# A hybrid layer on 8 cores: pass two in another order, weights cast on chip, most queries made inside the attention

### What is the reference?

```python
h = layernorm(x)                                   # x: 4 x 8192 x 1024
delta_in, Bs, Cs, residual = split(h @ W_proj.T, 4)
delta = softplus(delta_in @ W_delta.T + b_delta)
dA = exp(delta * A1) * B1;  dB = cumsum(delta * B1, axis=1)
uC = sum(h * Cs, axis=1);   Csum = sum(Cs, axis=1)
x = x + dA * uC + dB * Csum + residual * D
x = x + layernorm(x) @ (W + lora).T + b            # lora = up_aux @ (lora_up @ (lora_down @ down_aux))
h = layernorm(x)
q, k, v = h @ Wq.T + bq, h @ Wk.T + bk, h @ Wv.T + bv
x = x + softmax(q @ k.T / 32) @ v
x = x + layernorm(x) @ (W + lora).T + b
```

### What does the change do?

The weights of pass one no longer come by casting DMAs: 48 pieces of 512 KB are loaded in fp32 into three buffers and GpSimd casts each. The small low-rank products are moved behind the first tiles. In pass two GpSimd waits for u1b before it begins a tile's work, DVE takes the two small operations of the third mean behind u1b, and ScalarE squares x2 first, then normalizes the next x, and only then finishes the third normalization. The normalized rows are stored sorted by half, so that a core's own query tiles are whole tiles, and the chunks of keys are taken in the order 0, 2, 1, 3. The first keys and two groups of queries are asked for in the last steps of pass two. Only two groups of queries are multiplied before the attention; the other six go, four eighths of a group to a step, into the first 12 steps of the attention. The key biases (kap) are made one query tile at a time inside it, too. KT is laid out by key tile.

```diff
+CHUNK = (0, 2, 1, 3)
+
+
+def chunk_piece(r, q):
+
+    if r == 0:
+        return q - 14 if 14 <= q < 30 else None
     a, b = q * 10 // 16, (q + 1) * 10 // 16
     return a if b > a and a < 16 else None
...
+    stage_at = z1.at
+    zone2 = stage_at + 16384
 
     z2 = Arena(nc, zone2)
+    WrT = z2.new("WrT", [128, 8, 1024], BF16)
...
+    st = Arena(nc, stage_at)
+    stg = [st.new(f"stg{p}", [128, 1024], F32) for p in range(3)]
...
+    KT = [ch[p].new(f"KT{p}", [128, 16, 8, 128], BF16) for p in range(2)]
...
+                if i == 1:
+                    tensor_lora_down(t)
+                if i == 3:
+                    tensor_lora_up(t)
...
+                for m in range(8):
+                    tensor_lora_block(t, m)
...
-                t.wait_ge(wfold_ld, 64)
+                t.wait_ge(stg_p, 16)
...
+        for v in range(16):
+            if v >= 4:
+                t.wait_ge(q_cp, v - 3)
+            queries(t, v, Mq[v % 4][:, :])
+
+    def queries(t, v, ps):
+
+        j, e = v // 8, v % 8
+        if e == 0:
+            t.wait_ge(xqT_ld[j % 2], 64 * (j // 2 + 1))
+        for k in range(8):
+            ins = t.matmul(ps, M[:, k, e * 128:(e + 1) * 128], xqT[j % 2][:, k, :], start=(k == 0), stop=(k == 7))
+        ins.then_inc(q_mm, 1)
...
+                                   KT[r % 2][:, 4 * b:4 * b + 4, c, :], start=(c == 0), stop=(c == 7))
...
+            if 0 <= n < 12:
+                for v in range(16 + 4 * n, 20 + 4 * n):
+                    if v < 18:
+                        t.wait_ge(q_cp, 16)
+                    else:
+                        t.wait_ge(q_cp, v - 1)
+                    queries(t, v, EP[:, (v % 2) * 512:(v % 2) * 512 + 512])
...
+                for m in (1, 3, 5, 7):
+                    v.wait_ge(lora_mm, 3 + m)
+                    v.tensor_copy(W_eff[:, m, :], LoB[:, :]).then_inc(lora_v, 1)
...
+        v.wait_ge(stg_p, 48)
...
+        def mean3(i):
+
+            m = mv3[i % 2]
             v.wait_ge(x2_v, i + 1)
             v.scalar_tensor_tensor(m[:, 4:5], m[:, 0:1], -1.0 / 1048576.0, m[:, 0:1], ALU.mult,
...
+            if n >= 1:
+                mean3(n - 1)
+            if 0 <= n + 3 < NT:
                 scaled(n + 3)
...
+        def key_bias(q):
+
+            landed(v, xo_ld, q)
+            if q > 0:
+                v.wait_ge(kq_v, q)
+            v.scalar_tensor_tensor(junk2[:, :], xo[q % 2][:, :], ISQ, c2b[:, :], ALU.mult, ALU.mult,
+                                   accum_out=kap[:, q:q + 1]).then_inc(kq_v, 1)
+            v.wait_ge(kq_v, q + 1)
+            v.tensor_scalar_add(kap[:, q:q + 1], kap[:, q:q + 1], dotb[:, 9:10]).then_inc(kap_v, 1)
+
+        def queries_out(u):
+            j, e = u // 8, u % 8
+            v.wait_ge(q_mm, u + 1)
+            if e == 0:
+                landed(v, q_st, j - 2)
+            v.tensor_scalar_add(qo[j % 2][:, :, e, :], EP[:, (u % 2) * 512:(u % 2) * 512 + 512],
+                                c_col[:, e:e + 1]).then_inc(q_cp, 1)
...
             if n + 2 < NS:
                 maxima(n + 2, 1)
                 bias(n + 2)
+            if 0 <= n < 12:
+                for u in range(16 + 4 * n, 20 + 4 * n):
+                    queries_out(u)
+            if n + 3 < NQ:
+                key_bias(n + 3)
...
 
         for n in range(-6, NT + 1):
             if n >= 1:
+                square3(n - 1)
+            if n + 6 < NT:
+                normal1(n + 6)
+            if n >= 1:
                 rstd3(n - 1)
                 normal3(n - 1)
             if 0 <= n + 3 < NT:
                 decay(n + 3)
-            if n + 6 < NT:
-                normal1(n + 6)
...
+        def ask(u):
+            src = (wp0_d, wdT_d, wcT_d, wcN_d, wT_d, wrT_d)[u // 8]
+            k = u % 8
+            if u >= 3:
+                g.wait_ge(stg_p, u - 2)
+            g.dma_start(out=stg[u % 3][:, :], in_=src[k * 128:(k + 1) * 128, :]).then_inc(stg_ld[u % 3], 16)
+
+        def take(u):
+            k = u % 8
+            if u == 16:
+                g.wait_ge(lora_mm, 10)
+            if u == 32:
+                g.wait_ge(lora_cp, 6)
+                g.wait_ge(lora_v, 4)
+                g.wait_ge(cf_ld, 16)
+            landed(g, stg_ld, u)
+            st = stg[u % 3]
+            if u < 32:
+                g.tensor_copy((Wp0, WdT, WcT, WcN)[u // 8][:, k, :], st[:, :]).then_inc(stg_p, 1)
+            elif u < 40:
+                g.tensor_add(W_eff[:, k, :], W_eff[:, k, :], st[:, :]).then_inc(stg_p, 1)
+            else:
+                g.tensor_scalar_mul(WrT[:, k, :], st[:, :], Dcol).then_inc(stg_p, 1)
+
         g.wait_ge(xn1_s, 2)
-        for k in (0, 4):
-            g.dma_start(out=Wp0[:, k:k + 4, :], in_=rows_of(wp0_d, k, k + 4)).then_inc(wfold_ld, 16)
-        g.wait_ge(xn1_s, 8)
-        for k in (0, 4):
-            g.dma_start(out=WdT[:, k:k + 4, :], in_=rows_of(wdT_d, k, k + 4)).then_inc(wfold_ld, 16)
-        g.wait_ge(lora_mm, 10)
-        for j, (w, w_d, k) in enumerate(((WcT, wcT_d, 0), (WcT, wcT_d, 4), (WcN, wcN_d, 0), (WcN, wcN_d, 4))):
-            g.wait_ge(xn1_s, 18 + 4 * j)
-            g.dma_start(out=w[:, k:k + 4, :], in_=rows_of(w_d, k, k + 4)).then_inc(wc_ld, 16)
-        g.wait_ge(cf_ld, 16)
-        g.wait_ge(lora_cp, 10)
-
...
                     g.wait_ge(uc_mm, 1)
                     g.wait_ge(row_ld, 80)
+                g.wait_ge(u1_v, n + 4)
                 decay_in(n + 3)
             if 0 <= n + 1 < NT:
-                if n + 3 < NT:
-                    g.wait_ge(u1_v, n + 4)
                 x1_bias(n + 1)
             if n + 3 < NT:
                 decay_out(n + 3)
...
     def gpsimd_queries(g):
         for p in range(2):
-            g.wait_ge(xn3_st[p], 16 * NT // 2)
+            g.wait_ge(xn3_st[p], 32 * NT // 2)
+        for j in range(16):
+            load_v(g, 0, j)
         g.wait_ge(c_done, 1)
         g.wait_ge(c2_done, 1)
-        for j in range(8):
-            if j >= 2:
-                g.wait_ge(kq_v, 4 * (j - 1))
-            for h in range(2):
-                g.dma_start(out=xg[j % 2][64 * h:64 * h + 64, :, :],
-                            in_=sc_xn3[8 * j + h:8 * j + 8:2, 0:64, :].rearrange("a p c -> p a c")
-                            ).then_inc(xg_ld[j % 2], 16)
-            load_v(g, 0, 2 * j)
-            load_v(g, 0, 2 * j + 1)
-            if j >= 1:
-                g.wait_ge(q_cp, 8 * j)
-                g.dma_start(out=sc_qT[4 * j - 4:4 * j, :, :].rearrange("a p c -> p a c"),
-                            in_=qo[(j - 1) % 2][:, :, :, :]).then_inc(q_st[(j - 1) % 2], 16)
+        load_xo(g, 0)
+        load_xo(g, 1)
+        store_q(g, 0)
         load_qT(g, 0)
         load_qT(g, 1)
         load_qT(g, 2)
-        g.wait_ge(q_cp, 64)
-        g.dma_start(out=sc_qT[28:32, :, :].rearrange("a p c -> p a c"),
-                    in_=qo[1][:, :, :, :]).then_inc(q_st[1], 16)
-        g.wait_ge(kap_v, 1)
+        store_q(g, 1)
         g.dma_start(out=bv_bc[:, :], in_=rows_d[4:5, :].to_broadcast([128, 1024])).then_inc(bv_ld, 16)
 
     def gpsimd_attention(g):
...
-                y.dma_start(out=sc_xn3[i, :, :], in_=xn3b[i % 2][:, :]).then_inc(xn3_st[i % 2], 16)
+                for h in range(2):
+                    y.dma_start(out=sc_xn3[32 * h + i // 2, 64 * (i % 2):64 * (i % 2) + 64, :],
+                                in_=xn3b[i % 2][64 * h:64 * h + 64, :]).then_inc(xn3_st[i % 2], 16)
             if 0 <= n + 2 < NT:
                 flip2(n + 2)
 
+            if n == NT - 2:
+                y.wait_ge(y_mm, NT)
+                y.wait_ge(t_p, NT)
+                for p in range(2):
+                    y.wait_ge(xn3_st[p], 32 * 16)
+                flip_queries(y, 0)
+            for j in {NT - 2: range(0, 4), NT - 1: range(4, 10), NT: range(10, 16)}.get(n, ()):
+                flip_keys(y, 0, j)
+            if n == NT:
+                flip_queries(y, 1)
+
     def flip_keys(y, c, j):
-        y.dma_start_transpose(out=KT[c % 2][:, :, j * 128:(j + 1) * 128],
-                              in_=sc_xn3[16 * c + j, :, :]).then_inc(KT_ld[c % 2], 16)
+        y.dma_start_transpose(out=KT[c % 2][:, j, :, :],
+                              in_=sc_xn3[16 * CHUNK[c] + j, :, :]).then_inc(KT_ld[c % 2], 16)
+
+    def flip_queries(y, j):
+        if j >= 2:
+            y.wait_ge(q_mm, 8 * (j - 1))
...
+            if n in (2, 4, 6, 8):
+                flip_queries(y, n // 2 + 3)
```

More of the change, by code:

```diff
@@ L99, in build @@
     mv1 = base.new("mv1", [128, NT, 2], F32)
+    over_mv1 = Arena(nc, base.at - NT * 8)
     r1 = base.new("r1", [128, NT], F32)
@@ L112, in build @@
     dotb = base.new("dotb", [128, 10], F32)
-    kap = base.new("kap", [128, NQ], F32)
-    nb = [base.new(f"nb{p}", [128, NQ], F32) for p in range(2)]
-    l_run = base.new("l_run", [128, NQ], F32)
+    kap = over_mv1.new("kap", [128, NQ], F32)
+    nb = [over_mv1.new(f"nb{p}", [128, NQ], F32) for p in range(2)]
+    l_run = over_mv1.new("l_run", [128, NQ], F32)
```

(136 more changed lines are left out.)

41 lines of the change are left out of this document (2 added, 39 removed).

### Where does the old version spend its time?

How to read it: one execution, slowest core, us unless ns; L and a number is a source line. 1 busy time by engine, 2 the same in 40 slices (tenths; PEclk the granted TensorE clock), 3 DMA queues, 4 the chain that set the end, 5 groups by cost and what they waited for, 6 DMA issues and landing times.

```text
span 3319.8 us, 42892 instructions; the slowest of 8 cores (3293.0 to 3319.8 us)
## 1 busy us (share of the span) xinstructions
PE 3110.8 (94%) x14378; PEld 1387.2 (42%) x14378; DVE 1656.2 (50%) x2165; ACT 1101.8 (33%) x1708; POOL 1174.6 (35%) x897
## 2 busy tenths in 40 slices
PE   6898999999999557999999999999999999999997
PEld 2344434444444223444444444444444444444443
DVE  4447999999996121333333333333333345556553
ACT  4444777777776122111111111111111111111111
POOL 0145878777775110110101111111111154444443
PEclk9999999999999778999999999999999999999999
DMA  8963666555553995555546777667777576665563
GB/s 201 261 223 78 143 142 149 134 123 131 129 127 80 134 186 118 112 121 122 121 102 139 160 160 152 147 146 159 152 160 154 139 166 140 140 141 140 141 137 105
DMA packets 672585, 474.18 MB, mean 143 GB/s; under 512 B 584154, under 2 KB 584410, under 8 KB 672368
## 3 DMA queue, kind: packets, MB, share of 16 engines
q1 hardware_dynamic: 605168, 246.18, 38.3%
q0 software_dynamic: 67200, 225.26, 25.4%
HBM read 234.66 MB, written 109.05 MB: 104 GB/s over the span
## 4 chain that ended last, share of the span: by engine, by line
PE 79%; DVE 9%; issue 5%; SPq 3%; DMA 3%; ACT 1%; DVEq 0%; POOL 0%; ACTq 0%; POOLq 0%
PE PS L589 27%; PE PV L604 27%; PE EP L304 7%; PE PY L497 6%; SPq L1362 3%; PE G L340 2%; PE Mq L573 2%; DVE dl L796 2%; DVE g L762 2%; DVE x L770 2%; PE PF L304 2%; PE PZ L304 2%; DMA xqT<-sc_xn 1%; DMA xr<-x 1%; DVE bst L638 1%
## 5 line engine op out<-in xcount | busy, mean ns | idle before, releaser
L589 PE MATMUL PS<-KT,qT 128*128 128x512 bf16 x4096 | 908.3, 380 | 8.9 <-ACT P L1102 8.9
L604 PE MATMUL PV<-V,PT 128*128 128x512 bf16 x4096 | 904.9, 379 | 0.0
L589 PEld LDWEIGHTS PS<-KT,qT 128*128 128x128 bf16 x4096 | 401.8, 98 | 494.9 <-issue 14.3
L604 PEld LDWEIGHTS PV<-V,PT 128*128 128x128 bf16 x4096 | 400.5, 98 | 483.5
L853 DVE TENSOR_REDUCE mxs<-PS 128x1 f32<-128x1024 f32 x256 | 313.5, 1225 | 534.1 <-PE PS L589 534.1
L1252 POOL DMA_DIRECT2D sc_z<-zs x96 | 51.7, 539 | 1178.0 <-PE PS L589 1092.8
L1102 ACT ACTIVATE P<-PS,nb 128x2048 bf16<-128x2048 f32 x128 | 249.9, 1953 | 371.8 <-DVE nb L866 371.6
L1097 ACT ACTIVATE al<-nb,nb 128x1 f32<-128x1 f32 x96 | 28.3, 295 | 894.7 <-DVE nb L869 894.7
L304 PE MATMUL PZ<-W_dd,xnT 128*128 128x512 bf16 x1024 | 233.1, 381 | 5.6 <-DVE Cs L786 5.6
L497 PE MATMUL PY<-WrT,xnT 128*128 128x512 bf16 x1024 | 233.1, 381 | 0.0
L304 PE MATMUL PF<-W_eff,xn2T 128*128 128x512 bf16 x1024 | 231.5, 379 | 0.0
(11 more groups left out here) (163 smaller groups left out, 3373.4 us busy)
## 6 DMA issues: line engine op xcount, KB each, us to landing
xr<-x SPq DMA_DIRECT2D x128, 512.0 KB, 4.6
sc_z<-zs POOLq DMA_DIRECT2D x96, 512.0 KB, 5.3
zl<-sc_z POOLq DMA_DIRECT2D x96, 512.0 KB, 6.0
qT<-sc_qT POOLq DMA_DIRECT2D x128, 256.0 KB, 5.2
sc_x<-x SPq DMA_DIRECT2D x64, 256.0 KB, 3.2
sc_xn<-xn3b SPq DMA_DIRECT2D x64, 256.0 KB, 4.7
V<-sc_xn POOLq DMA_DIRECT2D x64, 256.0 KB, 10.0
x2l<-sc_x POOLq DMA_DIRECT2D x32, 512.0 KB, 5.5
```

The costliest lines, as they stand in the source:

```text
L589: ins = t.matmul(PS[:, b * 512:(b + 1) * 512], qT[m % 3][:, c, :], KT[r % 2][:, c, b * 512:(b + 1) * 512], start=(c == 0), stop=(c == 7))
L604: ins = t.matmul(PV[:, h * 512:(h + 1) * 512], PT[n % 2][:, j, :], V[r % 2][:, j, h * 512:(h + 1) * 512], start=(j == 0), stop=(j == 15))
```

### How long did it take before?

| | before |
|---|---|
| median of 3 runs | 3318.08 us (3311.86 to 3483.39) |
| profiled execution: time | 3321.58 us |
| its span on the slowest core | 3319.8 us (cores 3293.0 to 3319.8) |
| mean granted TensorE clock by core | 0.982 to 0.986 |
| TensorE (PE) busy | 3110.8 us, 94% |
| VectorE (DVE) busy | 1656.2 us, 50% |
| ScalarE (ACT) busy | 1101.8 us, 33% |
| GpSimd (POOL) busy | 1174.6 us, 35% |
| PE busy, 0 to 100 us | 91.7 us |
| PE busy, 420 to 700 us (pass two) | 262.6 of 280 us |
| DVE busy, the same stretch | 260.2 us |
| POOL busy, the same stretch | 221.3 us |
| PE busy, 1100 to 1150 us (query stage) | 16.3 of 50 us, clock 0.66 |
| PE busy, 1250 to 3200 us (mostly attention) | 1928.6 of 1950 us |

### Faster or slower?

The edit saved 3.3% of the run time.

The kernel after takes 3207.54 us (median of 4 runs, 3205.26 us the lowest) against 3320.1 us for the kernel before beside it: a ratio of 0.9667, 95% interval 0.965 to 0.9684, or 112.6 us less.

The account below looks back on a forecast made before the run. Transposing DMA was taken to bound the queries, and PE pass two once GpSimd waits for u1b. Savings of 50, 45 and 5 us less 6 given back: 3318 - 94 = 3224 us, 8 times in 10 between 3175 and 3272.

Parts of the forecast that it names:

- Pass two: 45 us forecast: Pass two: a tile goes from 12.25 to 11.5 us over some 60 tiles, saving 45 us.
- once GpSimd waits for it, u1b should shrink, and PE sets the pace: Pass two: u1b, 2.74 us on average beside GpSimd's ea, shrinks towards 1.2 us; PE then limits the tile.
- Queries: 50 us forecast: Between pass two and the attention: of 83 us of waits for xqT some 30 remain, saving 50 us.
- only two groups are left ahead of the attention: Query stage: eight groups become two, with sixteen keys; half the transposed bytes; the six others move into steps limited by PE.
- a part that the forecast had named too: Query stage: the transposes for keys and queries are partly asked for during pass two; no size of its own.
- at the slow price: Attention: the six moved groups only move, as about 92 us of the same matmuls.
- The waits for xqT, 83.3 us: Between pass two and the attention: the query products are 122.6 us of work with 83.3 us of waiting for xqT.
- the 30 forecast: Query stage: some 30 us of the 83 us of waits for xqT expected to remain.
- Pass one: 5 us forecast: Start of pass one: later low-rank products save perhaps 5 to 10 us, of which 5 is counted.
- GpSimd's 48 casts of the weights: Pass one: 48 casts of 2.1 to 2.8 us, with issues about 150 of 250 us, off the path if loads keep up.
- the way to a slower kernel that had been named: Staged loads hold pass one's end back some 80 us, pass two stays at 12.25 us a tile: about 3350 us.
- Given back in the twelve attention steps that took in the moved matmuls: 6 us forecast: Attention: DVE and DMA work in the twelve fuller steps costs 6 us.

### Why was the prediction right in its sum and wrong in two of its reasons?

The kernel got 112.6 us faster (3207.54 us against 3320.1); 94 us had been forecast, 3224 us with a range of 3175 to 3272. In the median of the eight cores the gain is 102.9 us, and it has two main causes. About half is pass two, 54.7 us, because no DVE operation with both inputs in SBUF runs beside one of GpSimd's any more. Most of the rest, 46.6 us, lies between the start of the queries and the end: TensorE waits 29.3 us for transposes in place of 70.9. Two parts of that were measured one at a time: 20.1 us hang on the other traffic beside the transposes, and 10.5 us on asking for them earlier.

**Pass two: 45 us forecast, 54.7 measured (827.3 to 772.6 us). The place was right and the size near.** u1b went from 2.74 to 1.23 us as said, and TensorE sets the pace, busy for 280.0 of 280 us. The forecast took a tile from 12.25 to 11.5 us over 60 tiles. The tile after takes 11.23 us, the sum of TensorE's own work, and 12.25 us was a common tile of before but not the mean: GpSimd's first operations of the 64 tiles stood 12.10 us apart before (275.56 to 1037.95 us on the slowest core) and 11.23 after, which makes 55 us over 63 steps. The two errors partly cancelled.

**The step "once GpSimd waits for it, u1b should shrink, and PE sets the pace" failed as a reason.** It gave the gain to one wait. With that wait kept and the two orders of DVE and ScalarE put back, pass two took 851.3 us, longer than the 827.3 of before. With the wait alone put back it took 831.0 us. With ScalarE's order alone put back it took 772.9 us, as in the full change. So two parts are needed together, GpSimd's wait and DVE's place for the third mean. Each without the other leaves a tile at 12.2 to 12.6 us, since there are two operations of DVE to be caught, u1b and the mean. The mean's operation on one element per partition, 0.15 us by itself, took 2.17 us on average in the kernel with both orders put back. The rows that would have told it were in the trace of before, the timeline first and then its group between 420 and 900 us (busy us, mean ns of one):

```profile
609.95 2.36 POOL L1181 TENSOR_TENSOR ea<-ea,u1b 128x1024 f32<-128x1024 f32 x1
...
610.96 1.37 DVE L750 SCALAR_TENSOR_TENSOR mv<-mv 128x1 f32<-128x1 f32 x1
```

```profile
L750 DVE SCALAR_TENSOR_TENSOR mv<-mv 128x1 f32<-128x1 f32 x39 | 41.6, 1068 | 4.4 <-DVE x L746 0.5
```

The mean started while GpSimd's operation ran (to 612.31 us) and ended with it.

**Queries: 50 us forecast, 48.3 measured. The size was right, but the step that only two groups are left ahead of the attention was not what gave it.** The stage is 131.2 us shorter, and the moved matmuls take 82.9 us in the attention. With all eight groups multiplied ahead of the attention and all else as in the change, the kernel took 3204.01 and 3208.45 us, the same as the full change; queries and attention together were 2167.6 us against 2169.3. So moving the groups adds nothing to the other parts; whether it would have hidden the waits without them was not run. That the size came out is therefore partly luck. What the stage gained with eight groups in it, 191.1 to 142.1 us, has other sources. Loading the 32 tiles of the key biases beside the transposes again cost 20.1 us in the stage; asking for keys and queries only when pass two had ended, a part that the forecast had named too, cost 10.5 (measured with two groups ahead); transposing half tiles in place of whole ones cost 4.7. If these add up, they make 35.3 of 49.0 us. No kernel separates the other 13.7 us: the keys no longer stand between the groups, the loads of the values are in another order, and KT's layout is new.

Not all of the 48.3 us is waiting. The waits fell by 41.6 us. The other 6.7 us are the same matmuls, 120.2 us before and 113.5 after: on the slowest core one took 405 ns in the stage of before, with a granted clock of 0.66 between 1100 and 1150 us, and 379 ns inside the attention. The forecast had moved them at the slow price, about 92 us for six groups, and they took 82.9.

**The waits for xqT, 83.3 us, were those of the slowest core.** The median of the eight was 70.9 us, and the one left is 29.3 us, close to the 30 forecast. The slowest core gained 116.1 us and the median core 102.9, as the cores' query stages came together (179.1 to 206.1 us before, 52.9 to 62.3 after). That and pass two make the time lower than forecast.

**Pass one: 5 us forecast, 2.8 measured (257.3 to 254.5 us), which is no more than kernels with the same pass one differ by (252.9 to 258.6 us).** GpSimd's 48 casts of the weights were dearer in the forecast than on the chip: the 32 plain ones take 1.04 us each and not 2.1 to 2.8, the price of the 16 that also add or scale, so all 48 are some 73 us. Their loads did not hold the end of the pass, so the way to a slower kernel that had been named (3350 us, with pass one held back by 80 us) had no ground. TensorE's early wait changed its name, not its length: before, it waited 13.9 us for the low-rank weights and 21.3 us for ScalarE's xn; after, 37.1 us for xn alone.

**Given back in the twelve attention steps that took in the moved matmuls: 6 us forecast, 1.7 measured.** The attention is 84.6 us longer, and its twelve pieces of 6.91 us of moved matmuls are 82.9.

### What carries over to other kernels?

Where DVE and GpSimd both work on SBUF all the time, put every DVE operation with two SBUF inputs, small ones too, into a gap in which GpSimd waits, and look at all of them at once: moving one of two gained nothing here. Look for operations whose time varies with what runs beside them; a mean of 1.07 us for one element per partition is such a mark. Before work is moved out of a stage that waits for transposes, ask what else loads the DMA engines there: here taking it away was worth 20.1 us of the stage, and moving the matmuls on top of that nothing. A forecast from the slowest core's waits should be set beside the other cores.

### What did the runs show of the hardware?

A DVE operation with two SBUF inputs that starts while GpSimd works on SBUF tensors is held until GpSimd's has ended. With GpSimd's wait put back, the one on one element per partition took 2.31 us in place of 0.15, ending at 606.25 beside GpSimd's 606.23 us. In the kernel before, u1b took 3.18 us in place of 1.23: GpSimd's operation ended 2.10 us after its start, and 1.08 us followed. In the other order GpSimd's is longer, 2.96 us in place of 2.36. DVE's operations with one input in PSUM kept 1.22 us beside GpSimd. The Trainium skill says of this, in "SBUF — State Buffer", section "Who interferes with whom", that a DVE instruction with two SBUF inputs contends with a GpSimd instruction that reads SBUF, that the pair of ports they share is an exclusive lock for the whole instruction, and that the one that comes second blocks. By that rule even the smallest operation is to be counted at the rest of GpSimd's; the trace agrees, with 2.31 us.

Transposing DMAs slow down beside plain loads: for 6.34 MB in 100 us they took 52.0% of the DMA engines' time with 10.40 MB beside them, and for 6.02 MB 37.3% with 6.29 MB beside them; the median one landed after 7.0 and 5.9 us. A transpose of 64 rows took about as long to issue as one of 128 at best (1.19 and 1.22 us), yet twice as many of them cost only 4.7 us in a stage of 142.1.
